# Bias rows of attention output and FFN added onto x by accumulating transfers, and the q/k bias copied into PSUM by ScalarE

### Which function is being tuned?

```python
sa, ca, ga, sb, cb, gb = (mod[:, 0], mod[:, 1], mod[:, 2], mod[:, 3], mod[:, 4], mod[:, 5])
ga = (2 * (ga >= 0) - 1) * jnp.maximum(jnp.abs(ga), 0.25)
gb = (2 * (gb >= 0) - 1) * jnp.maximum(jnp.abs(gb), 0.25)
h = _layernorm(x, axis=-1) * (1 + ca) + sa
# attention: q, k = elu(h @ W + b) + 1 and v = h @ Wv + bv, by head
#   kv = sum over rows of k v, out = q kv / (q . sum k + 1e-6), then out @ Wo + bo
x = x + ga * attention(h)
h = _layernorm(x, axis=-1) * (1 + cb) + sb
# ffn: hidden = h @ W1 + b1; q = hidden + phase * w_imag * sin(theta + 0.1 * hidden) * 0.1,
#   with phase = cos(theta) * w_real + sin(theta) * w_imag; then relu(q) @ W2 + b2
x = x + gb * ffn(h)
return x
```

### What does the change do?

- The matmul that began each Y bank with b2, and the one that began each attention output with bo, are gone. Instead GpSimd issues, for each batch, two transfers that add onto `xr` in place: `ga * bo` after the first layer norm has read x, and `gb * b2` after the second has read it. The rows lie in DRAM (`full_rows`, rows 3 and 4) and are read once for each of the 1024 rows of `xr`.
- The add of the attention output waits for the first of these transfers (`xbo_s`), and the last residual waits for the second (`xb2_s`).
- For groups 4 to 15, ScalarE copies the q/k bias, which lies in all partitions of `qk_b`, into the PSUM bank Q before each projection (`bias_seed`), and the projection accumulates onto it. TensorE waits for that copy (`seed_s`) in place of the bank. Groups 2 and 3 keep their bias matmul, and groups 0 and 1 their two.
- The split rows of bo and b2 and their work on VectorE are gone from the prologue.
- The second norm's transposes set the start flag only for the first of each bank and the stop flag for the last.

```diff
...
@@ -57,8 +57,9 @@
-    split_rows = nc.dram_tensor("split_rows", (BATCH, 2, QK + 2 * D), F32, kind="Internal").ap()
-    full_rows = nc.dram_tensor("full_rows", (BATCH, 3, D), F32, kind="Internal").ap()
+    split_rows = nc.dram_tensor("split_rows", (BATCH, 2, QK), F32, kind="Internal").ap()
+    bias_rows = nc.dram_tensor("bias_rows", (BATCH, 1, QK), F32, kind="Internal").ap()
+    full_rows = nc.dram_tensor("full_rows", (BATCH, 5, D), F32, kind="Internal").ap()
     ctx = ExitStack()
     with ctx:
...
@@ -263,15 +264,17 @@
             sp.dma_start(wo_sb[:, :, :], Wo.rearrange("(k p) n -> p k n", p=P)).then_inc(ld_wo, 16)
             sp.wait_ge(rows_s, 2)
+            sp.dma_start(bias_rows.rearrange("b o n -> b (o n)"), qk8).then_inc(rows_out, 16)
             sp.dma_start(split_rows[:, 0, 0:QK], sp_hi[:, 0:QK].bitcast(F32)).then_inc(rows_out, 16)
             sp.dma_start(split_rows[:, 1, 0:QK], sp_lo[:, 0:QK].bitcast(F32)).then_inc(rows_out, 16)
-            def load_qk_rows(b):
-
-                sp.dma_start(qk_rows[0:2, b % 2, :].bitcast(F32), split_rows[b, :, 0:QK]).then_inc(qk_rows_in, 16)
-
-            def load_o_rows(b):
-                sp.dma_start(o_rows[0:2, :].bitcast(F32), split_rows[b, :, QK:QK + 2 * D]).then_inc(o_rows_in, 16)
+            def load_qk_rows():
+
+                sp.dma_start(qk_rows[0:2, :].bitcast(F32), split_rows[1, :, 0:QK]).then_inc(qk_rows_in, 16)
+
+            def load_qk_b(b):
+
+                sp.dma_start(qk_b[:, :], bias_rows[b, 0:1, :].broadcast_to([P, QK])).then_inc(qk_b_in, 16)
             def load_prep_rows(b):
                 sp.dma_start(ga_b[:, :], full_rows[b, 0:1, :].broadcast_to([P, D])).then_inc(prep_rows_in, 16)
@@ -286,16 +289,14 @@
             sp.dma_start(stage_w1, W1.rearrange("(k p) n -> p k n", p=P)).then_inc(ld_w1, 16)
             sp.wait_ge(x_in, 16)
             sp.dma_start(xr[:, 1, :, :], x_v[1]).then_inc(x_in, 16)
-            sp.wait_ge(rows_s, 4)
-            sp.dma_start(split_rows[:, 0, QK:QK + 2 * D], sp_hi[:, QK:QK + 2 * D].bitcast(F32)).then_inc(rows_out, 16)
-            sp.dma_start(split_rows[:, 1, QK:QK + 2 * D], sp_lo[:, QK:QK + 2 * D].bitcast(F32)).then_inc(rows_out, 16)
-            sp.dma_start(full_rows.rearrange("b r d -> b (r d)"), full8).then_inc(rows_out, 16)
-            sp.wait_ge(b2_s, 2)
+            sp.wait_ge(rows_s, 5)
+            sp.dma_start(full_rows[:, 0:4, :].rearrange("b r d -> b (r d)"), full8).then_inc(rows_out, 16)
+            sp.dma_start(full_rows[:, 4, :], gb28).then_inc(rows_out, 16)
             sp.wait_ge(zeros_s, ZEROS)
             sp.wait_ge(rows_out, 80)
-            load_qk_rows(1)
+            load_qk_rows()
+            load_qk_b(LEAD)
             load_prep_rows(0)
-            load_o_rows(0)
             load_gb(0)
             sp.wait_ge(w1_hi_s, 1)
             sp.wait_ge(w1_lo_s, 1)
@@ -304,26 +305,20 @@
             for b in range(2, XR):
                 sp.wait_ge(x_in, 16 * b)
                 sp.dma_start(xr[:, b, :, :], x_v[b]).then_inc(x_in, 16)
-            sp.wait_ge(qk_rows_in, 16)
-            load_qk_rows(2)
             sp.wait_ge(mg_s, 1)
             load_prep_rows(1)
             def batch(b, left):
                 G = b * GPB
-                if left >= 1:
-                    sp.wait_ge(o_mm, 2 * G + 4)
-                    load_o_rows(b + 1)
                 if left >= 2:
                     sp.wait_ge(mg_s, b + 2)
                     load_prep_rows(b + 2)
                 sp.wait_ge(y_out, TPG * (G + 1))
                 sp.dma_start(out_v[b, :, 0:TPG, :], xr[:, b % XR, 0:TPG, :]).then_inc(x_out0, 16)
                 if left >= 3:
-                    sp.wait_ge(qk_rows_in, 16 * b + 32)
-                    sp.wait_ge(qk_mm, TPG * (G + AHEAD))
-                    load_qk_rows(b + 3)
+                    sp.wait_ge(seed_s, TPG * (G + 2))
+                    load_qk_b(b + 3)
                 if left >= 1:
                     sp.wait_ge(z_s, 2 * G + 4)
                     load_gb(b + 1)
...
@@ -417,9 +412,24 @@
                 gp.tensor_scalar(wk[:, f % 4, :], wk[:, f % 4, :], 1.0, cur_f[:, g, FC + f:FC + f + 1],
                                  ALU.mult, ALU.add).then_inc(tb_s, 1)
+            def add_bo(b):
+
+                stand_wait(gp, held, xn_a_s, TPG * GPB * b + TPG * GPB)
+                if not (isinstance(b, int) and b == 0):
+                    stand_wait(gp, held, xbo_s, 16 * b)
+                gp.dma_start(xr[:, b % XR, :, :], full_rows[b, 3:4, :].unsqueeze(1).broadcast_to([P, ROWS, D]),
+                             accum_op=ALU.add).then_inc(xbo_s, 16)
+
+            def add_b2(b):
+
+                stand_wait(gp, held, xn_b_s, TPG * GPB * b + TPG * GPB)
+                gp.dma_start(xr[:, b % XR, :, :], full_rows[b, 4:5, :].unsqueeze(1).broadcast_to([P, ROWS, D]),
+                             accum_op=ALU.add).then_inc(xb2_s, 16)
+
             def residual(G, b, g):
                 stand_wait(gp, held, z_s, 2 * G + 2)
+                stand_wait(gp, held, xb2_s, 16 * b + 16)
                 for t in range(TPG):
                     place = xr[:, b % XR, g * TPG + t, :]
                     gp.tensor_tensor(place, zv[:, t, :], place, ALU.add).then_inc(y_out, 1)
@@ -433,11 +443,14 @@
             add_exp_k(1)
             add_exp_q(1, 0, 1)
             rstd_a(3)
+            gp.wait_ge(rows_out, 80)
+            add_bo(0)
             add_exp_k(2)
             add_exp_q(2, 1, 0)
             q_times_ksum(1, 0, 1)
             rstd_b(0)
             q_scale(1, 0, 1)
+            add_bo(1)
             rstd_a(AHEAD)
             def window(b, g, do_a, do_b, do_kv, more_a):
@@ -450,6 +463,10 @@
                     c = C + f
                     if f == 3 + late and do_b:
                         rstd_b(J)
+                    if f == 0 and g == 1 and do_a:
+                        add_bo(b + LEAD)
+                    if f == 7 and g == 0:
+                        add_b2(b)
                     if f == 1 and do_kv:
                         add_exp_k(H - 1)
                     if f > 0:
...
@@ -496,6 +511,16 @@
                     act.wait_ge(cura_s, H + 1)
                 act.activation(h[0][:, ch, :], banks[ch][:, :], ACT.Identity,
                                scale=cur_a[:, g, ch:ch + 1]).then_inc(hT_hi_s, 1)
+
+            def bias_seed(J, H, t, b):
+
+                if t < 2:
+                    act.wait_ge(h2_lo_s, 2 * J + 2)
+                else:
+                    act.wait_ge(kpos_s, TPG * H + t - 1)
+                if t == 0:
+                    act.wait_ge(qk_b_in, 16 * (b - LEAD) + 16)
+                act.activation(Q[t % 2][:, :], qk_b[:, :], ACT.Copy).then_inc(seed_s, 1)
             def negative_part(H, t):
...
@@ -612,6 +634,10 @@
                     if f == 7 and do_a:
                         negative_part(H, 2)
                     turns(c, G, g, f)
+                    if f == 5 and do_a:
+                        bias_seed(J, H, 0, b + LEAD)
+                    if f == 6 and do_a:
+                        bias_seed(J, H, 2, b + LEAD)
                     if f == 1 and do_kv:
                         exps(H - 1, 0)
                     if not (first and f < 2):
@@ -625,6 +651,8 @@
                     if f == 1 and do_kv:
                         exps(H - 1, 1)
                     if f == 5 and do_a:
+                        bias_seed(J, H, 1, b + LEAD)
+                    if f == 5 and do_a:
                         negative_part(H, 0)
                     if f == 3 and do_a:
                         hT_high(H, 0, g)
@@ -636,6 +664,8 @@
                         h2_high(J, 0, 1 - g)
                         h2_high(J, 1, 1 - g)
                     sine(c, g, f)
+                    if f == 6 and do_a:
+                        bias_seed(J, H, 3, b + LEAD)
                     if f == 5 and g == 0 and not is_last(b):
                         copy_prep(b + 1, J)
@@ -722,21 +752,9 @@
                 link(dve.tensor_scalar(mag8, g8, 0.0, 2.0, ALU.is_ge, ALU.mult))
                 link(dve.scalar_tensor_tensor(out=g8, in0=mag8, scalar=-1.0, in1=neg8, op0=ALU.add, op1=ALU.mult))
                 dve.tensor_copy(full8[:, 0:2 * D], g8).then_inc(rows_s, 1)
-                for i in range(2):
-                    link(dve.tensor_tensor(go8[:, i * D:(i + 1) * D], g8[:, 0:D], bo8, ALU.mult))
-                link(dve.tensor_copy(sp_hi[:, QK:QK + 2 * D], go8))
-                dve.tensor_tensor(sp_lo[:, QK:QK + 2 * D], go8, sp_hi[:, QK:QK + 2 * D].bitcast(F32),
-                                  ALU.subtract).then_inc(rows_s, 1)
-
-            def rows_of_b2():
-
-                dve.wait_ge(b2hi_s, 1)
-                link(dve.tensor_scalar(cr[0:2, 0, 0:1], ident[0:2, 1:2], -2.0, 1.0, ALU.mult, ALU.add))
-                link(dve.tensor_scalar(zv[0:2, 3, :], b2h[:, 0:D].bitcast(F32), cr[0:2, 0, 0:1], None, ALU.mult))
-                for i in range(2):
```

(80 more changed lines are left out.)

### Where does the old version spend its time?

How to read it: one execution, slowest core, us unless ns; L and a number is a source line. 1 busy time by engine, 2 the same in 40 slices (tenths; PEclk the granted TensorE clock), 3 DMA queues, 4 the chain that set the end, 5 groups by cost and what they waited for, 6 DMA issues and landing times.

```text
span 759.3 us, 12866 instructions
## 1 busy us (share of the span) xinstructions
PE 710.8 (94%) x4267; PEld 622.8 (82%) x4267; DVE 597.3 (79%) x1232; ACT 431.9 (57%) x682; POOL 362.8 (48%) x455
## 2 busy tenths in 40 slices
PE   6998859999999999999999999999999999899995
PEld 4576748888888889798888889798888988788885
DVE  3864686879798887878797887878798867988974
ACT  1423427575745757476645758476655757556563
POOL 3043424346454555546454555537364555546342
PEclk9979878999999999999999999999999999999999
DMA  5250000000011000200011000200010000000001
GB/s 197 115 190 0 15 0 2 1 15 30 1 42 64 1 28 7 83 14 28 0 35 69 0 28 7 83 14 28 1 36 14 3 28 8 28 2 28 35 1 55
DMA packets 9913, 25.33 MB, mean 33 GB/s; under 512 B 1026, under 2 KB 6222, under 8 KB 8852
## 3 DMA queue, kind: packets, MB, share of 16 engines
q1 hardware_dynamic: 9740, 24.81, 9.0%
q10 hardware_dynamic: 136, 0.05, 0.0%
HBM read 16.38 MB, written 8.48 MB: 33 GB/s over the span
## 4 chain that ended last, share of the span: by engine, by line
PE 60%; DVE 23%; issue 8%; ACT 4%; POOL 3%; DMA 1%; DVEq 1%; SPq 0%; POOLq 0%; ACTq 0%
PE U L1028 5%; PE U L1030 5%; PE U L1029 5%; PE Y L1028 5%; PE Y L1029 5%; PE Y L1030 5%; PE Q L1028 4%; PE Q L1029 4%; PE Q L1030 3%; DVE xn_b L852 3%; DVE a_lo L878 2%; DVE wk L866 2%; DVE wk L872 2%; PE V L1028 2%; PE Q L1105 2%
## 5 line engine op out<-in xcount | busy, mean ns | idle before, releaser
L417 POOL TENSOR_SCALAR wk<-wk,cur_f 128x512 f32<-128x512 f32 x128 | 96.2, 752 | 115.3 <-DVE wk L872 115.3
L1028 PE MATMUL Y<-w_hi,a_hi 128*128 128x256 f32 x512 | 149.0, 291 | 2.3 <-DVE a_lo L878 2.3
L1029 PE MATMUL Y<-w_lo,a_hi 128*128 128x256 f32 x512 | 144.5, 282 | 0.0
L1030 PE MATMUL Y<-w_hi,a_lo 128*128 128x256 f32 x512 | 144.4, 282 | 0.0
L552 ACT ACTIVATE nt<-U,cur_f 128x512 int32<-128x512 f32 x128 | 88.0, 687 | 95.2 <-PE U L1030 93.5
L878 DVE SCALAR_TENSOR_TENSOR a_lo<-wk,a_hi 128x512 fp32r<-128x512 f32 x128 | 107.5, 839 | 30.4 <-ACT a_hi L566 30.4
L872 DVE SCALAR_TENSOR_TENSOR wk<-wk,gcoef,U 128x512 f32<-128x512 f32 x128 | 93.6, 732 | 27.3 <-ACT wk L558 26.9
L1028 PE MATMUL U<-h_hi,w_hi 128*128 128x512 f32 x256 | 108.9, 425 | 4.7 <-DVE wk L872 2.5
L558 ACT ACTIVATE wk<-wk,cur_f 128x512 f32<-128x512 f32 x128 | 92.4, 722 | 30.4 <-DVE wk L866 30.2
L866 DVE SCALAR_TENSOR_TENSOR wk<-U,nt 128x512 f32<-128x512 f32 x128 | 87.9, 686 | 23.3 <-ACT nt L552 22.0
L392 POOL TENSOR_TENSOR kf<-kf,er 128x512 f32<-128x512 f32 x32 | 44.7, 1402 | 122.3 <-ACT er L512 121.9
(11 more groups left out here) (188 smaller groups left out, 1541.1 us busy)
## 6 DMA issues: line engine op xcount, KB each, us to landing
xr<-in_L_attn_x SPq DMA_DIRECT2D x8, 1024.0 KB, 4.9
out<-xr SPq DMA_DIRECT2D x16, 512.0 KB, 2.6
stage<-in_L_ffn_W SPq DMA_DIRECT2D x2, 1024.0 KB, 5.4
q_ring<-in_L_wmod SPq DMA_DIRECT2D x1, 1536.0 KB, 6.4
ga_b<-full_rows SPq DMA_DIRECT2D x8, 128.0 KB, 2.8
bv_b<-full_rows SPq DMA_DIRECT2D x8, 128.0 KB, 3.0
gb_b<-full_rows SPq DMA_DIRECT2D x8, 128.0 KB, 2.9
stage<-in_L_attn_Wq SPq DMA_DIRECT2D x1, 256.0 KB, 9.2
```

The costliest lines, as they stand in the source:

```text
L417: gp.tensor_scalar(wk[:, f % 4, :], wk[:, f % 4, :], 1.0, cur_f[:, g, FC + f:FC + f + 1], ALU.mult, ALU.add).then_inc(tb_s, 1)
L1028: pe.matmul(out, a[0], b[0], start=first, stop=False)
L1029: pe.matmul(out, a[0], b[1], start=False, stop=False)
L1030: return pe.matmul(out, a[1], b[0], start=False, stop=last)
```

### How long did it take before?

| | |
|---|---|
| median of 3 runs | 759.34 us (757.49 to 759.91) |
| profiled execution: time, span | 761.09 us, 759.3 us |
| TensorE busy | 710.8 us (94%) |
| VectorE busy | 597.3 us (79%) |
| ScalarE busy | 431.9 us (57%) |
| GpSimd busy | 362.8 us (48%) |
| chain that ended last | PE 60%, DVE 23%, issue 8%, ACT 4%, POOL 3% |
| DMA | 25.33 MB, mean 33 GB/s |

### What happened to the run time?

New time over old: 1.0132, so slower.

The changed kernel took 769.21 us (median of four, 765.43 to 773.87) against 759.62 us before (also a median of four, 757.49 to 760.63): slower, at a ratio of 1.0132 with a 95% interval of 1.0109 to 1.0155. The profiled execution is the longest of the four, 773.87 us with a span of 772.2 us and a mean granted clock of 0.962. The other three had 0.978 at 765.43 us, 0.973 at 769.03 us and 0.966 at 769.40 us. So what the trace shows of half clock is the upper end of what the runs had.

A forecast was written before the change was run, and what follows sets the result against it. TensorE was taken to set the pace. Per window, 1.4 us saved less 0.4 us for the first copy gave 1.0 us, times 12, plus 1.4 us for attention output in the last windows: 13 us, so 746 us, range 738 to 764.

The forecast's parts named there:

- 0.4 us for the first copy: Before each projection: ScalarE's first copy starts only after h_lo, so TensorE gets Q at 353.0 instead of 352.64 us.
- 0.2 us for handing the bank over: Part of the first copy's delay: some 0.2 us for handing Q to TensorE, beside 0.60 us for the activation.
- TensorE at full clock: Steady windows of 41 us: TensorE busy for 40.80 and 39.31 us at the full granted clock.
- a matmul taken away is worth its own pace: TensorE in steady windows: each removed bias matmul of 512 columns saves 0.23 us where nothing else becomes later.
- counted as 0.46 us a window: Attention output: its two removed bias matmuls lie on TensorE's chain and count at 0.23 us each.
- the two that start Y as nothing: Chunk 3, just after gate_out: the chain runs through VectorE, so removing Y's two matmuls counts as nothing.
- The issue of the transfers was taken as hidden: GpSimd: it idles half of the time, so issuing sixteen accumulating transfers of 1 MB costs nothing.
- The danger named in the forecast: GpSimd: an issue could hold it many microseconds; at net 2 us for each of sixteen, 778 us; chance of slower 0.20.
- the other three copies have slack: ScalarE, the q/k bias copies after the first: they cost nothing, as ScalarE is 60% busy.
- the transfers land long before they are needed: Sixteen accumulating transfers of 1 MB: each has more than half a window before its result is read.

### Why was the prediction wrong?

The forecast was a saving of 13 us, 759 to 746 us. The change cost 9.6 us (ratio 1.0132). Below, a slot is the time from ScalarE's first activation of one FFN chunk to that of the next, eight to a window, and two windows (even and odd) make a batch. All figures by slot are from the profiled executions, in windows 2 to 11. By these the forecast asked for 2.0 us less in a batch, and it took 2.14 us more.

**The main cause is when ScalarE's first copy of the q/k bias starts.** It can start only when both halves of h_lo have been read from the banks. In the window of a batch's first group TensorE has by then done everything else, so it stands still for 1.15 us where it stood still for 0.5 us before, and that comes right after another stand of 1.0 us for `kvm`, the masked kv sums that VectorE makes. In four of five such windows of the profiled run TensorE was then granted half clock for about 3.4 us, which lengthened the slot by another 1.5 us. With that copy's wait cut to the half of h_lo that it needs, and everything else of the change in place, the ratio to the kernel before fell from 1.0132 to 0.9970: 12 us, from a start that is some 0.7 us earlier in each window. Without that copy it was 0.9939.

**A step that failed: 0.4 us for the first copy.** It was read from one window, that of a batch's second group, where twelve such windows were taken to be alike. For that kind it was right (0.3 us measured). In the other kind, where the reading of the kv sums on VectorE pushes h_lo back and leaves TensorE nothing to do, the same copy costs 0.7 us, which is more than the 0.23 us matmul that it replaces. Part of that term was 0.2 us for handing the bank over; the trace shows 0.06 us from the end of the copy (228.01) to the matmul (228.07).

**What the sum did not have: the clock.** The forecast took TensorE at full clock for the whole steady part. In the kernel before the traces agree with that (1.00 in windows 2 to 14), with stands of 1.0 and 0.5 us in each even window. With 1.15 us in place of the 0.5 us the clock fell to 0.51, in four of five windows with the whole change, in two of five with the copies alone. The timed runs agree: the fastest of the changed kernel, 765.4 us, had a mean clock of 0.978 and the slowest, 773.9 us, had 0.962. By the Trainium skill, page "TensorE: Matmul & The Clock Gate", section "A second HAM failure mode: psum-queue depth-cycling", which tells of another kernel, short stands of TensorE between groups of matmuls can make the clock fall again and again; the traces here agree, with stands of 1.0 and 1.15 us.

**The step that cost the forecast its saving: "a matmul taken away is worth its own pace".** Even with the first copy started early, and no half clock in windows 2 to 11, a batch took 85.75 us against 85.84 us, and the kernel 0.3% less, not the forecast 1.7%. The matmuls were gone, but TensorE waited for VectorE and GpSimd instead, in two places.

The first is the attention output. Its two matmuls were counted as 0.46 us a window, and the two that start Y as nothing. With all four gone, the slot of chunk 2 became 0.46 us shorter and the slot of chunk 3 0.42 us longer, in every kernel that lacked them, with the transfers or with nothing in their place. VectorE's work in these two slots stands at the same offsets before and after, to 0.01 us in the window that I compared, and TensorE waits for it: 8.7 us in total for `wk`, where it waited 1.7 us before. In that window the next product into U began 6.35 us after the slot of chunk 2 did before the change, and 6.31 us after it now, with a wait of 0.73 us: TensorE had been no more than 0.04 us behind VectorE. So 64 removed matmuls were worth about nothing: with the transfers and no copies the kernel took 757.9 us against 758.8 us before.

The second is the three later projections. Their slots did become shorter, by 0.42 us in slot 6 and 0.21 to 0.24 us in slot 7 (three matmuls of 0.23 us). But the transposes of q in the slot 0 behind them need GpSimd's scaled q, which comes by way of VectorE. In odd windows it starts 16.7 to 16.8 us after slot 5 before the change, after it, and with the copies alone. So slot 0 gave back what slots 6 and 7 had saved, and the stretch from slot 5 of an odd window to the end of the next slot 0 stayed at 21.6 to 21.8 us.

**The issue of the transfers was taken as hidden.** GpSimd idled for half of the span, yet an issue kept it from its next operation for about 1.1 us, and in one place VectorE's work beside it on xn_a, the normalised x of the first layer norm, took 2.4 to 2.5 us in place of 1.7 us. That made `q_scale`, GpSimd's scaling of q, about 0.8 us later. Alone that cost 0.15 us a batch, since TensorE came to the transposes of q no earlier than before. With the copies, which bring TensorE there sooner and `q_scale` later still (by the first copy's wait), the odd window's slot 0 grew by 1.1 us, against 0.2 us without the transfers. This is why the parts do not add up: per batch the copies alone cost 0.56 us, the transfers alone 0.19 us, both together 2.14 us, and of the 1.4 us between, 0.8 us is this slot and 0.6 us the more frequent half clock. With the issues moved the loss moved to the other window (5.34 us from 4.27 us) and the time stayed at 769.8 us. The danger named in the forecast, an issue that holds GpSimd for many microseconds, did not come.

**What was right:** that the other three copies have slack (TensorE waited for none of them), that Y's matmuls give nothing, and that the transfers land long before they are needed (17.2 us each; one wait of 0.2 us for them in the whole run).

What stays open is why the half clock followed in two of five windows with the copies alone or with the transfers taken out, in four with the whole change and in five with the issues moved, although the two stands of TensorE are equally long in all of them. No run took the first stand, for `kvm`, away. Nor is it clear why window 12, which has no projections, had one such stretch too in four of the kernels (its slot 5 took 8.8 to 9.0 us there and 6.9 to 7.6 us in the others), with the first copy earlier among them. TensorE's stand for `kvm` in that window was 2.6 us in these four and in two that had no half clock, and 1.9 us in the two others.

### What carries over to other kernels?

A copy that takes a matmul's place moves from an engine's time into its wait: look up, in every kind of window that the program has, what the copy waits for and whether the engine has work until then, and let it wait for exactly the reader of its own bank. When the engine that sets the pace stands still once already, a longer second stand close by can cost more in clock than in time. And where two engines are level, as TensorE and VectorE were here, work taken from one of them is worth nothing until the other is relieved too. A slot that became shorter is not yet a saving: look whether a later one gives it back.

### What did the runs show of the hardware?

- A DMA issued by GpSimd, 1 MB in 1,024 rows of 1 KB that are added to SBUF, shows as 1.5 to 1.7 us on GpSimd and lets its next operation start after 1.0 to 1.14 us. It landed 17.2 us after its issue (median of 16), while a plain load of 1 MB took 5.0 us. The Trainium skill, page "DMA: Bandwidth & Descriptors", section "Anatomy of one DMA — SWDGE (gpsimd) path", gives a fit for transfers from this engine, 2.0 us and bytes over 436e3, from which 4.4 us is an estimate for 1 MB; the trace differs for accumulating ones, by a factor of four. Plain transfers of 128 KB to `ga_b` took 8.9 us at the median in the changed kernel, where they took 2.8 us before; no engine waited for those.
- Half clock for 3.4 us cost 1.5 us of time. In windows 2 to 11 it came after stands of TensorE of 1.0 and 1.15 us close together in 13 of 20 cases (four kernels), and after stands of 1.0 and 0.5 us in none of 20 (four kernels).
- VectorE's four-piece xn_a took 2.4 to 2.5 us where GpSimd issued an accumulating transfer and ran `add_bias` beside it, and 1.7 to 1.8 us elsewhere.
